# A fused adaLN block (chunked attention and a gated FFN): opening and period 0 reordered, projections added a slot later, the FFN in three stages, seven LayerNorm tiles evicted by ScalarE

### What is the reference?

```python
def reference(x, pos, Wq, Wk, Wv, Wpost, Wrel, per_dim_scale, W_r, W_k, W_v, mu_r, mu_k, c, wmod):
    sa, ca, ga, sb, cb, gb = split6(silu(c) @ wmod)          # one row of 1024 for each sequence
    ga, gb = sign(ga) * max(|ga|, 0.25), sign(gb) * max(|gb|, 0.25)
    h = layernorm(x) * (1 + ca) + sa
    x = x + ga * attn(h)
    h = layernorm(x) * (1 + cb) + sb
    return x + gb * ffn(h)

def attn(h):                                                 # 8 heads of 128, chunks of 12 rows
    q, k, v = h @ Wq.T * scale, h @ Wk.T * K_SCALE, h @ Wv.T
    # each chunk of 12 queries sees its own 12 rows and the 12 rows before
    logits = q @ k_ctx.T + rel_shift(q @ (pos @ Wrel.T).T)
    return (softmax(50 * tanh(logits / 50)) @ v_ctx) @ Wpost.T

def ffn(h):
    prev = h moved down by one row
    xr, xk = mix(h, prev, mu_r), mix(h, prev, mu_k)
    return sigmoid(xr @ W_r) * (relu(xk @ W_k) ** 2 @ W_v)
```

### What does the change do?

- Period 0: the first four projections move from slots 22, 24, 28, 33 to 28, 29, 32, 35; the `wpost` row blocks are gated one to a slot in slots 19 to 27 (before, two to a slot in 18 to 21), and `gate(0)` moves from slot 16 to 18. All eight row blocks of ga are issued in the opening (before, four).
- Everywhere in attention VectorE adds a projection one slot after TensorE makes it.
- Tiles 7, 8, 10, 11, 13, 14, 15 are evicted from PSUM by ScalarE (`h_evict`), in the slot of their transposes; VectorE did it a slot later. ScalarE also evicts four of the eight k units of block 0.
- FFN: h2 has two buffers (`wt[3]` beside `hb[2]`), the LayerNorm runs two stages ahead of the matmuls, and the mixes for k2 one stage ahead. Projections 15 and 16 come between the r and v2 units of stage 0 (before, ahead of r).

```diff
-POST_AT = {22: 0, 24: 1, 28: 2, 33: 3, 45: 4, ...}
+POST_AT = {28: 0, 29: 1, 32: 2, 35: 3, 45: 4, ...}
-STG_AT.update({18 + i: [("wpost", 2 * i), ("wpost", 2 * i + 1)] for i in range(4)})
-STG_AT.update({24 + 3 * i + j: [(("wr", "cb")[j], i)] for i in range(8) for j in range(2)})
+STG_AT.update({19 + i + i // 4: [("wpost", i)] for i in range(8)})
+STG_AT.update({28 + 5 * i // 2 + j: [(("wr", "cb")[j], i)] for i in range(8) for j in range(2)})
...
+    def h2_of(f):
+        return wt[3] if f % 2 else hb[2]
...   tensor
-            if ct in (1, 3, 5):
-                transposes(4 + ct // 2)
+            if ct in (3, 5, 7):
+                transposes(3 + ct // 2)
...
-            if g == 16:
+            if g == 18:
                 gate(0, "ga")
...
-        post(15)
-        post(16)
...
+            if (kind, f, i) == ("v2", 0, 0):
+                post(15, next_bank)
+                post(16, next_bank)
...   vector
-        column(0, "ca")
         for ct in range(8):
             mod("sa", ct)
+        column(0, "ca")
...
-        evict(6)
-        for i in range(8):
+        for i in (0, 1, 2, 7):
             k_evict(0, i)
+        evict(6)
...
-            if g - 1 in LN_AT:
+            if LN_AT.get(g - 1, 7) not in ACT_LN:
                 evict(LN_AT[g - 1])
-            if g in POST_AT:
-                post(POST_AT[g], 0)
-                post(POST_AT[g], 1)
+            if g - 1 in POST_AT:
+                post(POST_AT[g - 1], 0)
+                post(POST_AT[g - 1], 1)
...
+        normed(1)
         for tl in (15, 16):
             post(tl, 0)
             post(tl, 1)

         for f in range(6):
-            new = [n for n in range(NTILE + 3 * f + 3, NTILE + 3 * f + 6) if n < 2 * NTILE]
             if f:
                 mix_r(f)
-            for j, n in enumerate(new):
-                stats(n)
-                if j:
-                    norm(new[j - 1])
-            if new:
-                norm(new[-1])
+            if f < 5:
                 first_column(f + 1)
-                last_column(f + 1)
                 mix_diff(f + 1)
                 mix_k(f + 1)
+            if 0 < f < 4:
+                normed(f + 2)
             for i in range(2 * len(FB[f])):
                 rv(f, i)
+            if f == 0:
+                normed(2)
...   scalar
+        def h_evict(n):
+            a.wait_ge(p_tr, n + 1)
+            if ln_dests(n)[0][0] >= 3:
+                a.wait_ge(p_v, 8 * ln_dests(n)[0][0] - 16)
+            for b, at, lo, m in ln_dests(n):
+                for ct in range(8):
+                    i = a.activation(out=hb[b % 3][:, CW * ct + at:CW * ct + at + m],
+                                     in_=pt_of(n)[:, 128 * ct + lo:128 * ct + lo + m], func=AF.Identity,
+                                     scale=col["ca"][:, ct:ct + 1], bias=col["sa"][:, ct:ct + 1])
+            i.then_inc(a_he, 1)
...
             if g in BD_AT:
                 bd_evict(BD_AT[g])
+            if LN_AT.get(g) in ACT_LN:
+                h_evict(LN_AT[g])
...   h2_evict
-            a.wait_ge(d_xr, f)
+            if f == 1:
+                a.wait_ge(p_po, 2 * NTILE)
+                a.wait_ge(d_col, 4)
+            else:
+                a.wait_ge(d_xr, f - 1)
+                a.wait_ge(d_d, f)
...
                 relu2(f, i)
+                if f == 1 and i == 7:
+                    h2_evict(2)
             elif kind == "r":
                 r_evict(f, i)
-                if f < 5 and i == 3:
-                    h2_evict(f + 1)
+                if f < 4 and i == 5:
+                    h2_evict(f + 2 if f else 1)
...   sync
-        for n in range(48, 52):
+        for n in range(48, 56):
             stage(n)
...
+            if g == 116:
+                for tl in FB[1]:
+                    load_x(NTILE + tl)
```

More of the change, by code:

```diff
@@ L55 @@
 LN_AT = {3: 7, 9: 8, 15: 9, 27: 10, 33: 11, 39: 12, 51: 13, 56: 14, 61: 15, 66: 16, 75: 17, 81: 18, 87: 19}
-POST_AT = {22: 0, 24: 1, 28: 2, 33: 3, 45: 4, 51: 5, 57: 6, 63: 7, 75: 8, 81: 9, 87: 10, 93: 11, 105: 12, 111: 13, 117: 14}
+POST_AT = {28: 0, 29: 1, 32: 2, 35: 3, 45: 4, 51: 5, 57: 6, 63: 7, 75: 8, 81: 9, 87: 10, 93: 11, 105: 12, 111: 13, 117: 14}
 STG_AT = {8 + i: [("ga", i)] for i in range(8)}
-STG_AT.update({18 + i: [("wpost", 2 * i), ("wpost", 2 * i + 1)] for i in range(4)})
-STG_AT.update({24 + 3 * i + j: [(("wr", "cb")[j], i)] for i in range(8) for j in range(2)})
+STG_AT.update({19 + i + i // 4: [("wpost", i)] for i in range(8)})
+STG_AT.update({28 + 5 * i // 2 + j: [(("wr", "cb")[j], i)] for i in range(8) for j in range(2)})
 STG_AT.update({48 + i: [("sb", i)] for i in range(8)})
@@ L170, in build_program @@
     a_re, a_ka, a_th = sem("act_relu"), sem("act_ka"), sem("act_tanh_r")
+    a_k0, a_he = sem("act_k0"), sem("act_hevict")
     d_h0, a_h0, d_q0, d_hx = sem("dv_h0"), sem("act_h0"), sem("dv_q0"), sem("dv_hevict_next")
@@ L202, in xbuf @@
             return xt[t % 3], s_xt[t % 3], (6, 5, 5)[t % 3] + t // 9
-        if t // 3 % 3 == 1:
+        if t // 3 % 3 == 2:
             return (gt, acc, xc[1])[t % 3], s_xf[t % 3], t // 9
@@ L224, in pt_of, with dve_k, evicted @@
         return PT[:]
+    def dve_k(b, ot):
+        return 8 * b + ot - 3 if b else (ot + 1 if ot < 3 else 4)
+    ACT_LN = (7, 8, 10, 11, 13, 14, 15)
+    def evicted(n):
+        if n in ACT_LN:
+            return a_he, ACT_LN.index(n) + 1
+        return d_he, sum(1 for m in range(4, n + 1) if m not in ACT_LN)
     def act_q(b, ot):
@@ L269, in transposes @@
             if n >= 4:
-                t.wait_ge(*((d_he, n - 4) if n > 4 else (a_q, 3)))
-            if n in (10, 13):
-                t.wait_ge(d_hx, (n - 7) // 3)
+                t.wait_ge(*(evicted(n - 1) if n > 4 else (a_q, 3)))
+            if n in (7, 10, 13):
+                t.wait_ge(d_hx, (n - 4) // 3)
             if n == 0:
@@ L300, in qk_unit @@
             if ot == 0 and b:
-                t.wait_ge(d_he, LN_HI[b] - 4)
+                t.wait_ge(*evicted(LN_HI[b] - 1))
+                for m in range(LN_HI[b] - 2, max(LN_HI[b] - 4, 6), -1):
+                    t.wait_ge(*evicted(m))
                 t.wait_ge(a_cast, USE_NO["w" + kind] + 8)
@@ L305, in qk_unit @@
             else:
-                ps, w, lo, n, done = pd(("k", b, ot), d_k, 8 * b + ot + 1), wt[1], 0, bn + 12, p_k
+                ps, w, lo, n, done = pd(("k", b, ot), d_k, dve_k(b, ot)), wt[1], 0, bn + 12, p_k
             for ct in range(8):
@@ L349, in scores @@
             sc, q, k, x = PA[3 * gn % 2], qb[b % 2], kb[b % 2], shc[gn % 2]
-            t.wait_ge(d_k, 8 * b + 8)
+            t.wait_ge(d_k, dve_k(b, 7))
+            if gn == 0:
+                t.wait_ge(a_k0, 4)
             t.wait_ge(d_sk, gn + 1)
@@ L379, in attend, with post @@
             m.then_inc(p_av, 1)
-        def post(tl):
+        def post(tl, bank=pd):
             r = ROWS[tl]
@@ L385, in post @@
             for hf in range(2):
-                ps = pd(("po", tl, hf), d_po, 2 * tl + hf + 1)
+                ps = bank(("po", tl, hf), d_po, 2 * tl + hf + 1)
                 for h in range(H):
@@ L492, in tensor, with next_bank @@
             banks[i] = (d_nrm, 20) if i in (5, 6) else (a_ln, 20)
-        banks[7] = (d_he, NTILE - 1)
+        banks[7] = evicted(NTILE + 2)
         m_no = 0
+        def next_bank(key, done, value):
+            nonlocal m_no
+            bk = m_no % 8
+            m_no += 1
+            t.wait_ge(*banks[bk])
+            banks[bk] = (done, value)
+            BANK[key] = FBANK[bk]
+            return FBANK[bk]
         for kind, f, i in f_units():
@@ L502, in tensor @@
                 t.wait_ge(d_wg, 16)
-            bk = m_no % 8
-            t.wait_ge(*banks[bk])
-            ps = BANK[(kind, f, i)] = FBANK[bk]
             if kind == "k2":
-                banks[bk] = (a_ka, 8 * f + i + 1)
-                k2_unit(ps, f, i)
+                k2_unit(next_bank((kind, f, i), a_ka, 8 * f + i + 1), f, i)
             else:
+                ps = next_bank((kind, f, i), a_th if kind == "r" else d_rv, 6 * f + i + 1)
                 tl, hf = FB[f][i // 2], i % 2
                 src, w = (hb[1], wt[4]) if kind == "r" else (kb[1], wt[1])
-                banks[bk] = (a_th if kind == "r" else d_rv, 6 * f + i + 1)
                 r = ROWS[tl]
@@ L518, in tensor @@
                 m.then_inc(p_r if kind == "r" else p_v2, 1)
-            m_no += 1
     def vector(v):
@@ L573, in evict @@
                 v.wait_ge(p_v, 24)
-            for b, at, lo, m in ln_dests(n)[0:1] if n in (9, 12) else ln_dests(n):
+            for b, at, lo, m in ln_dests(n)[0:1] if n in (6, 9, 12) else ln_dests(n):
                 for ct in range(8):
@@ L590, in evict_next @@
             b, at, lo, m = ln_dests(n)[1]
-            v.wait_ge(p_v, 8 * b - 16)
+            if b >= 3:
+                v.wait_ge(p_v, 8 * b - 16)
             for ct in range(8):
@@ L703, in post @@
                             op=ALU.add).then_inc(d_po, 1)
[L705 to L710, removed]
```

(76 more changed lines are left out.)

### Where does the old version spend its time?

How to read it: one execution, slowest core, us unless ns; L and a number is a source line. 1 busy time by engine, 2 the same in 40 slices (tenths; PEclk the granted TensorE clock), 3 DMA queues, 4 the chain that set the end, 5 groups by cost and what they waited for, 6 DMA issues and landing times.

```text
span 633.7 us, 9988 instructions; the slowest of 8 cores (625.0 to 633.7 us)
## 1 busy us (share of the span) xinstructions
PE 511.7 (81%) x3136; PEld 285.0 (45%) x3136; DVE 410.9 (65%) x762; ACT 304.1 (48%) x456; POOL 58.6 (9%) x83
## 2 busy tenths in 40 slices
PE   0228788868199998899969988997939989898997
PEld 0124354535045555465535545553415444444452
DVE  5963761698757776869755658433469494939573
ACT  2007755554146655544626776762145454444521
POOL 3100101111011111102010110000101000010100
PEclk9999899896699999999989997998979999899999
DMA  7999999782748887657811687121905152332121
GB/s 217 304 319 315 315 339 249 246 231 61 236 148 266 268 223 253 193 168 206 250 63 68 195 228 208 67 95 47 250 31 190 29 200 50 138 51 81 38 101 37
DMA packets 44835, 110.48 MB, mean 174 GB/s; under 512 B 18704, under 2 KB 19152, under 8 KB 44784
## 3 DMA queue, kind: packets, MB, share of 16 engines
q1 hardware_dynamic: 42736, 104.64, 53.8%
q0 software_dynamic: 2048, 5.21, 3.5%
HBM read 88.58 MB, written 17.81 MB: 168 GB/s over the span
## 4 chain that ended last, share of the span: by engine, by line
PE 49%; DVE 22%; issue 10%; DMA 9%; ACT 7%; SPq 1%; DVEq 1%; POOL 0%; ACTq 0%; POOLq 0%
PE PD L388 10%; PE PD L308 8%; PE PD L318 7%; PE PD L515 5%; PE PA L515 4%; DVE q L735 3%; DVE acc L617 2%; DVE h L748 2%; ACT h L989 2%; PE PA L399 2%; PE PD L399 2%; DMA st<-wmod 2%; PE PD L287 2%; DMA shx<-mir 2%; PE PT L276 2%
## 5 line engine op out<-in xcount | busy, mean ns | idle before, releaser
L308 PE MATMUL PD<-h,wt 128*128 128x420 bf16 (+2 forms) x520 | 100.9, 342 | 3.6 <-DVE k L657 1.9
L388 PE MATMUL PD<-wt,av 128*128 128x512 bf16 (+1 forms) x272 | 67.6, 406 | 12.2 <-DVE wt L649 9.0
L318 PE MATMUL PD<-wt,h 128*120 128x512 bf16 (+1 forms) x320 | 76.3, 393 | 0.0
L1065 POOL TENSOR_TENSOR mv<-mv,c_nh 128x1 f32<-128x1 f32 (+1 forms) x34 | 33.1, 974 | 431.4 <-DVE mv L543 431.4
L308 PEld LDWEIGHTS PD<-h,wt 128*128 128x128 bf16 x520 | 49.3, 99 | 44.3 <-issue 7.9
L318 PEld LDWEIGHTS PD<-wt,h 128*120 128x120 bf16 (+1 forms) x320 | 42.1, 136 | 26.4 <-issue 4.0
L916 ACT ACTIVATE q<-PD,c_q 128x408 bf16<-128x408 f32 (+1 forms) x34 | 20.2, 604 | 67.7 <-PE PD L308 65.3
L702 DVE TENSOR_TENSOR xc<-PD,xc 128x512 f32<-128x512 f32 (+1 forms) x34 | 23.4, 690 | 45.1 <-PE PD L388 45.1
L906 ACT CAST wt<-st 128x1024 bf16<-128x1024 f32 x32 | 33.5, 1062 | 36.1 <-DMA st<-wq 33.8
L956 ACT ACT_TABLE_LOAD x20 | 25.7, 1283 | 49.4 <-PE PA L370 49.3
L388 PEld LDWEIGHTS PD<-wt,av 128*128 128x128 bf16 (+1 forms) x272 | 27.3, 103 | 47.7 <-issue 22.8
(11 more groups left out here) (151 smaller groups left out, 918.0 us busy)
## 6 DMA issues: line engine op xcount, KB each, us to landing
st<-wmod SPq DMA_DIRECT2D x36, 512.0 KB, 7.5
xc<-x_in SPq DMA_DIRECT2D x17, 512.0 KB, 6.2
x2d<-xc SPq DMA_DIRECT2D x16, 512.0 KB, 4.1
out<-st SPq DMA_DIRECT2D x16, 512.0 KB, 2.7
xt<-x_in SPq DMA_DIRECT2D x15, 512.0 KB, 9.1
wt<-wmod SPq DMA_DIRECT2D x12, 512.0 KB, 8.9
st<-wk SPq DMA_DIRECT2D x12, 512.0 KB, 6.2
st<-wv SPq DMA_DIRECT2D x12, 512.0 KB, 9.1
```

Of the source, the lines that this page charges most:

```text
L308: m = t.matmul(out=ps[:, 0:n], lhsT=w[:, 1024 * ct + 128 * ot:1024 * ct + 128 * ot + 128], rhs=hb[b % 3][:, CW * ct + lo:CW * ct + lo + n] ...
L318: mm = t.matmul(out=ps[0:m, 0:512], lhsT=hb[b % 3][:, CW * ct + g0:CW * ct + g0 + m], rhs=wt[2][:, 1024 * ct + 512 * hf:1024 * ct + 512 * ...
L388: m = t.matmul(out=ps[0:r, 0:512], lhsT=avt[tl % 4][:, 128 * h:128 * h + r], rhs=wt[3][:, 1024 * h + 512 * hf:1024 * h + 512 * hf + 512], ...
L1065: g.tensor_tensor(out=mv[n % 3][0:r, 3:4], in0=mv[n % 3][0:r, 2:3], in1=cNH[0:r, :], op=ALU.pow).then_inc(g_pow, 1)
```

### How long did it take before?

| | before |
|---|---|
| median of 3 runs | 636.09 us (635.88 to 636.38) |
| the profiled execution's own time | 635.34 us |
| span of its slowest core, that of the profile | 633.7 us (cores 625.0 to 633.7) |
| PE busy | 511.7 us (81%) |
| DVE busy | 410.9 us (65%) |
| ACT busy | 304.1 us (48%) |
| chain that ended last | PE 49%, DVE 22%, issue 10%, DMA 9%, ACT 7% |

### Did it help?

New time over old: 0.9912, so faster.

| | before | after |
|---|---|---|
| median, the two kernels measured together | 635.94 us | 630.63 us |
| ratio, with its 95% interval | | 0.9912 (0.9889 to 0.9934) |
| the profiled execution's own time | 635.34 us | 628.05 us |
| spans of the 8 cores | 625.0 to 633.7 us | 620.5 to 626.2 us |
| DVE busy, slowest core | 410.9 us | 393.7 us |

The kernel became 0.9% faster, some 5.6 us of 636; 25 us were forecast, and the range began at 599 and ended at 623 us.

What follows compares the result with a forecast made beforehand. TensorE was taken to bound the kernel wherever fed. Period 0 (11 us) plus FFN (15.6 us) gave 26.6 us; 25 were taken, some returning as ScalarE waits, giving 611 us, range 599 to 623.

Steps and rivals of the forecast that it cites:

- no longer stands behind projections: Attention, period 0: VectorE was to lose tile evictions and stop waiting behind projections; no separate size was given.
- Period 0: 11 us forecast: Attention, period 0: 9 us from the first projection's wait for gated wpost rows, 2 us from the lower clock.
- FFN: 15.6 us forecast: FFN: about 4 us at the wait for mix_k ahead of stage 1, plus 11.6 us from later stages.
- The part that the forecast took from the later stages: FFN later stages: 34.05 us against 31.2 us of matmuls, so 2.9 us for each of four stages, 11.6 us.
- The part that it took from the beginning: FFN, ahead of stage 1: the 9.8 us mix_k wait nearly goes, r(1) waits instead, about 4 us won.
- the strongest way to the other side: ScalarE's transpose waits and evictions delay other work: TensorE loses 28 us, r(1) still waits; about 640 us; slower 0.08.
- 2 us of clock for 9 us of waiting: Period 0: 2 us for the lower granted clock, added to the removed 9 us wait for gated wpost rows.

### Why was the prediction wrong?

It forecast 611 us (599 to 623) and the change took 630.63 us, a ratio of 0.9912. The direction was right; one large cost was booked as a gain, and one of two gains arrived and was lost again.

**The main cause.** Three things add up. The FFN in three stages alone makes the kernel 1.8% faster (624.38 us, ratio 0.9822). VectorE's adding of each projection one slot (one step of the kernel's schedule) later takes most of that away: the changed kernel with only the adds put back into the slot of their matmuls takes 619.35 us, ratio 0.9748, so the late add costs 1.64% of 636, some 10 us. Everything else (opening, period 0, ScalarE's evictions) gives some 0.7%, under 5 us: the kernel without late adds has a ratio of 0.9748 (0.9722 to 0.9774), the FFN part alone 0.9822 (0.9782 to 0.9863).

**The step that failed: the late add was booked as a gain.** The forecast said that VectorE "no longer stands behind projections" and charged nothing for it. VectorE's wait there was 45.1 us in the kernel before (us in total, times, longest):

```profile
DVE xc L702 <- PE PD L388: 45.1, 30, 3.9
```

But VectorE was not the bottleneck: with the adds put back it waits 40.6 us there again, and that kernel is the faster one. What the waiting bought was the early release of PSUM: a projection fills two of three banks. With the add one slot later the next slot must run on the third. Three of the seventeen projections, those of tiles 3, 7 and 10, are followed in the next slot by a k unit and then a position-score unit, which needs the first bank again. At tile 3 TensorE waits 0.8 us for it. At tiles 7 and 10 the eviction of that k unit comes ahead of the add in VectorE's order, and with it a LayerNorm tile's statistics (tile 7) or eviction (tile 10); TensorE stands 2.6 and 2.8 us, on all eight cores, and the 16 matmuls behind each wait take 4.68 and 4.63 us, against 3.00 us with the add in its own slot. So each of these two places costs some 4.5 us: with only these two adds late, the kernel has a ratio of 0.9928, and the steps between scores there are 21.8 and 21.1 us against 17.2 and 16.4 us with none late. What the other fifteen late adds cost is too little to be told apart here (0.9912 with them, 0.9928 without). Just behind such a wait, between 367 and 372 us of the change, the granted clock (third number from the end) is 0.67:

```profile
367.00:372.00 5.00, 5.00 (x28) 2.58 (x29) 0.91 (x2) 2.22 (x3) 1.05 (x2) 0.67 0.73 181
```

and in the kernel with the adds in their own slot, in the same place of the work, 1.00:

```profile
356.00:360.00 4.00, 4.00 (x38) 2.59 (x37) 3.11 (x10) 3.32 (x5) 0.00 (x0) 1.00 0.59 227
```

The clock is 1.00 from 358 to 362 us, ahead of the wait; from 362 to 367 us TensorE is busy for 2.17 us only; from 366.9 to 370 us the clock is 0.50, and 0.67 is a mean of stretches at 1.2 and at 2.4 GHz. These are the two levels that the Trainium skill names in "TensorE: Matmul & The Clock Gate", Part 1, where it also says that the idle state is the slow one and that activity lifts it. The trace agrees: full speed ahead of the wait, half of it for a while behind.

VectorE idles 3.77 us for a k unit while a finished projection lies ready. That fits what "Perfetto Trace Analysis" of the Trainium skill, section "Tensor Engine Instruction", says of the order of VectorE, ScalarE and GpSimd: strictly first in, first out. The trace agrees, at 362.99 us of the change: idle for 3.77 us, then the k unit's eviction, and only then the adds.

**Period 0: 11 us forecast; some 10 us arrived and were lost again in period 1.** The wait of 9.0 us for the gated `wpost` rows did go, and the changed kernel reaches the scores of group 4, the first of period 1, 15.3 us earlier (162.6 against 177.9 us, medians of the cores). One projection that used to lie ahead of that point now lies behind it; it took 5.20 us on the slowest core, so the true lead was some 10 us, about what was forecast. From there to the scores of group 8 the change needs 75.4 us, the kernel before 61.8 us: 13.6 us more, of which a projection at full clock is 3.46 us. The remaining 10.1 us eat the lead up, and the stretch from scores 0 to 8 is 128.2 us, against 128.0 us.

The largest part, 5.7 us, goes between the scores of groups 4 and 5: 25.2 us against 19.5 us, with two projections in both kernels. There TensorE waits for LayerNorm tile 10 before it can transpose it, on all eight cores 4.4 us after and 1.4 us before (first row after, second before, each on the slowest core):

```profile
173.37 1.01 PE L290 MATMUL PT<-c_id,xn 128*128 128x128 bf16 x8 [4.40 <-DVE xn L580]
```

```profile
189.85 0.61 PE L276 MATMUL PT<-c_id,xn 128*128 128x128 bf16 x8 [1.42 <-DVE xn L557]
```

and the clock of this step is 0.86, against 1.00. VectorE is busy for 9.71 of the 10 us from 164 to 174 us, and four gated `wpost` row blocks stand in its order ahead of the normalising of that tile:

```profile
164.10 3.48 DVE L673 TENSOR_TENSOR wt<-st,gate 128x1024 bf16<-128x1024 f32 x3
...
170.33 1.23 DVE L673 TENSOR_TENSOR wt<-st,gate 128x1024 bf16<-128x1024 f32 x1
...
172.16 0.86 DVE L580 TENSOR_SCALAR xn<-xt,mv 128x1024 bf16<-128x1024 f32 x1
```

So the gating, spread over more slots and no longer waited for by the first projection, now stands ahead of a LayerNorm tile. The wait is shown; that the gating is its cause is read from the order, and no run took it away. The step takes 25.1 or 25.2 us (median of the cores) in every kernel with this order of period 0, whichever other part was undone.

Between groups 5 and 6 the change takes 20.9 us against 14.8 us, 2.6 us more than the projection that came in. There the third of the four packed projections needs a residual tile whose load SyncE issues behind a staged row block, and TensorE stood 1.2 to 4.0 us on the cores. With that load issued first this wait goes on all cores, and the stretch from scores 0 to 8 is 124.4 us against 126.4 us, but three of eight cores lose 3 to 6 us two steps later, behind other loads, and the kernel's ratio did not change (0.9747 against 0.9748). The last 1.8 us, between groups 6 and 8 (29.4 against 27.6 us), go with the adds in their own slot (27.3 us).

**FFN: 15.6 us forecast, 11.2 us measured** (scores 19 to the end, 217.3 before, 206.1 us after). The mechanism was right. The part that the forecast took from the later stages, 11.6 us, came out: from the start of r(1), the first r unit of stage 1, to the end 150.0 us before and 139.2 us after. That the size fits is in part luck: the forecast had read one stage, 34.05 us, and took 2.9 us four times. From one first r unit to the next the stages went from 34.2, 35.6, 35.6 and 25.6 us to 32.5, 31.1, 31.1 and 25.6 us: 1.7 us, twice 4.5 us, and nothing for the last. The part that it took from the beginning, 4 us, did not come: from the last scores to r(1) 66.9 us before and 67.0 us after. The wait of 9.8 us in front of k2 of stage 1 went, and r(1) waits 10.1 us instead, for `mix_r` behind three output tiles and three LayerNorm tiles in VectorE's order, as the forecast said; only its price was put too low.

**ScalarE's evictions**, the strongest way to the other side that the forecast named, behaved as described and cost nothing that shows. Waits of scores on the reciprocal rose from 5.9 to 13.8 us, and with VectorE evicting again they were 8.1 us; but that kernel takes 629.23 us (0.9900 against 0.9912), since in period 0, where most of the wait lay, both reach the scores of group 4 at the same time.

### What carries over to other kernels?

Idle time of an engine that stands waiting at a PSUM tile may be what frees the bank in time: before moving an eviction later, list in order what the other engine issues until it needs that bank again, and what then stands ahead of the eviction in its own engine's queue. A wait that goes from one period is only a gain if the next period does not end on something else, so compare the starts of the same piece of work in both traces, and count exactly the work that has been moved across that point. Work that is taken off one wait and spread over later slots is still there: look what stands behind it in its engine's order. And a change of several parts that moves the time little is worth taking apart: here one part gained 1.8%, and another gave most of it back.

### What did the runs show of the hardware that was not expected?

A wait of 2.6 to 2.8 us of TensorE cost some 4.5 us: 16 matmuls behind it took 4.63 and 4.68 us instead of 3.00 us. That is over half as much again as the wait itself, and the forecast's sum for the waits that it removed had only 2 us of clock for 9 us of waiting.
